# Two samples' worth of output rows per matmul tile: 64x128 row tiles in place of 64x64 tiles, and the output written over the input

## The chip, the core and the metric

The kernel runs on one core of a Trainium2 chip. The time is that of the device for one execution, in microseconds (us). TensorE multiplies, from SBUF into PSUM (8 banks of 512 fp32 columns on 128 partitions); VectorE (DVE) and ScalarE (ACT) work between PSUM and SBUF; the queues of SP and ACT issue the transfers, which 16 DMA engines carry out.

## What is computed

128 samples `x` of 64 channels by 1024 positions each get a 64x64 matrix of their own, mixed from 8 shared ones by weights that a small network computes from `cond`; the product, a bias and `x` itself are added.

```python
h = jax.nn.gelu(embedding @ W0 + b0, approximate=False)
h = jax.nn.gelu(h @ W1 + b1, approximate=False)
att = jax.nn.softmax((h @ W2 + b2) / T, axis=-1)
agg_w = jnp.einsum('bk,koi->boi', att, weight[..., 0])
agg_b = att @ bias_k
out = jnp.einsum('boi,bih->boh', agg_w, x) + agg_b[:, :, None]
return x + out
```

All of it is fp32. `x` and the output are 33.55 MB each.

## The kernel before

**Layout.** Four samples are a quad, and there are 32 quads (`QUADS`); two quads are an eighth, and there are 16 eighths (`EIGHTS`), each loaded by one transfer of 2048 KB and stored by one. On the 128 partitions of a quad stand 4 samples (`t`) by 32 channel pairs (`q`); the two channels of a pair (`r`, the parity) follow each other along the free dimension with 1024 positions each. `ring` has ten slots (`SLOTS`) of one eighth.

**Preparation** (lines 142 to 253). The small network gives `att`; line 301 mixes the 64x64 matrices with 32x32 tiles into PSUM, and lines 177 and 250 bring them to `blocks`. For each quad, input parity `ri` and output parity `ro`, `blocks` holds on the 64 partitions of two samples a 64x64 block: the two samples' 32x32 matrices on its diagonal. The identity is added in there, which makes the residual part of the product. `bias_mixed` (line 239) holds the bias of each output row.

**Matmul stage** (lines 315 to 336). An eighth is worked off in two passes, one for each output parity `ro`. In a pass four 64x64 tiles are in use at once: two row halves `i` (samples 0 and 1, samples 2 and 3) and two quads `j`, with the output of tile (i, j) on the PSUM partitions of half `i ^ j`. A pass fills four of PSUM's eight banks; the next uses the other four. Each product is the sum of two matmuls, for `ri` 0 and 1, each 512 positions wide, and a pass has 16 of them by the program. Each fp32 matmul shows as two weight loads and two matmuls in the profile, hence 1024 records at line 331 for 512 in the program. TensorE waits ahead of pass `ro` of eighth n for the adds of the same pass of eighth n-1 (line 321).

**Adds.** As soon as a pass is done, VectorE adds the bias to the rows of quad `j` = 0, which stand on their own partitions, in one instruction of 128x1024 (line 259), and ScalarE does the same for quad `j` = 1, whose halves stand crossed, in two of 64x1024 (line 188). Both write to the slot ahead of the one that holds the input (`out_slot(n)` is `(n - 1) % SLOTS`). When both passes are through, ScalarE's queue issues the store (line 193).

**Order of transfers.** SP issues the loads. Nine go out without a wait on a store; load n, for n of 9 and over, waits until store n-9 has landed (line 128).

Of the kernel before, what the change touches and what calls it, by code (L numbers as in the profile page):

```python
# [5 lines left out]
def cond_resid_kernel(nc, x, cond, w0, b0, w1, b1, w2, b2, weight, bias_k, out):  # L6

    fp32 = mybir.dt.float32
    ALU = mybir.AluOpType
# [3 lines left out]
    B, C, H = x.shape  # L13
# [14 lines left out]
    assert TG * B == BANK and TR * SETS == NB and 2 * 2 * HB == NB and SETS * TR * TG == Q  # L28
# [7 lines left out]
    with ctx:  # L36
# [7 lines left out]
        ring = sb("ring", [P, SLOTS, 2, 2 * H])  # L44
# [30 lines left out]
        bias_mixed = sb("bias_mixed", [P, 2, 2, EIGHTS])  # L75
# [26 lines left out]
        multiplied = sem("multiplied")  # L102
        straight_added, crossed_added = sem("straight_added"), sem("crossed_added")
# [3 lines left out]
        def mixed_weights(crossed, ro):  # L107

            return (psum[:, crossed * TR * BANK:(crossed + 1) * TR * BANK]
                    .rearrange("p (m e n) -> p e n m", e=2, n=QUADS)[:, ro, :, :])  # L110

        def block_places(crossed, ro, u):
            return blocks[:, :, ro ^ crossed, ro, u, :]

        def out_rows(ro, j):

            return psum[:, (2 * ro + j) * H:(2 * ro + j + 1) * H]

        def out_slot(n):
            return (n - 1) % SLOTS  # L120

        @block.sync
        def _(sp):
            for n in range(EIGHTS):
                if n >= SLOTS - 1:

                    before = n - (SLOTS - 1)
                    sp.wait_ge(stored[before % SLOTS], 16 * (before // SLOTS + 1))
                if n == 0:

                    sp.dma_start(ring[:, 0, 0, :], x_eights[0, :, 0, :]).then_inc(first_quad_in, 16)
                    sp.dma_start(w1_sb[:], w1).then_inc(w1_in, 16)
                    sp.dma_start(w2_sb[:], w2).then_inc(w2_in, 16)
                    sp.dma_start(ring[:, 0, 1, :], x_eights[0, :, 1, :]).then_inc(x_in[0], 16)
                else:
                    sp.dma_start(ring[:, n % SLOTS, :, :], x_eights[n]).then_inc(x_in[n % SLOTS], 16)
# [17 lines left out]
        def _(act):  # L154
# [20 lines left out]
            for ro in range(2):  # L175
                for u in range(2):
                    last = nc.scalar.activation(block_places(1, ro, u), mixed_weights(1, ro), ACT.Identity,  # L177
                                                scale=sample_mask[:, u:u + 1])
# [3 lines left out]
            for n in range(EIGHTS):  # L182

                for ro in range(2):
                    act.wait_ge(multiplied, 2 * n + ro + 1)
                    for half in range(2):
                        here, there = slice(half * C, (half + 1) * C), slice((1 - half) * C, (2 - half) * C)
                        last = nc.scalar.activation(ring[there, out_slot(n), 1, ro * H:(ro + 1) * H], out_rows(ro, 1)[here, :],  # L188
                                                    ACT.Identity, bias=bias_mixed[here, ro, 1, n:n + 1])
                    last.then_inc(crossed_added, 1)  # L190
                act.wait_ge(straight_added, 2 * n + 2)
                act.wait_ge(crossed_added, 2 * n + 2)
                act.dma_start(out_eights[n], ring[:, out_slot(n), :, :]).then_inc(stored[n % SLOTS], 16)
# [4 lines left out]
        def _(dve):  # L198
# [37 lines left out]
            for j in range(2):  # L236
                for w in range(T):
                    rows = slice((w ^ 2 * j) * Q, (w ^ 2 * j) * Q + Q)
                    last = nc.vector.tensor_copy(bias_mixed[rows, :, j, :],  # L239
                                                 bias_ps[rows, :, :].rearrange("p r (n j w) -> p j w r n", j=2, w=T)  # L240
                                                 [:, j, w, :, :])
# [5 lines left out]
            for ro in range(2):  # L247
                for u in range(2):
                    eye = sample_eyes[:, u:u + 1, :].to_broadcast([P, QUADS, Q])
                    last = nc.vector.scalar_tensor_tensor(  # L250
                        out=block_places(0, ro, u), in0=mixed_weights(0, ro), scalar=sample_mask[:, u:u + 1], in1=eye,
                        op0=ALU.mult, op1=ALU.add)
# [3 lines left out]
            for n in range(EIGHTS):  # L256
                for ro in range(2):
                    dve.wait_ge(multiplied, 2 * n + ro + 1)
                    nc.vector.tensor_scalar(ring[:, out_slot(n), 0, ro * H:(ro + 1) * H], out_rows(ro, 0),  # L259
                                            bias_mixed[:, ro, 0, n:n + 1], None, ALU.add).then_inc(straight_added, 1)  # L260

        @block.tensor
        def _(pe):
# [51 lines left out]
            for n in range(EIGHTS):  # L315
                if n == 0:
                    pe.wait_ge(first_quad_in, 16)
                pe.wait_ge(x_in[n % SLOTS], 16 * (n // SLOTS + 1))
                for ro in range(2):
# [16 lines left out]
                    last.then_inc(multiplied, 1)  # L336
# [24 lines left out]
```

## Time and profile before

| | us |
|---|---|
| median of 3 runs (lowest, highest) | 167.04 (166.72, 167.07) |
| profiled execution | 166.78 |
| its span, first to last instruction | 164.9 |
| busy in it: TensorE matmul / ScalarE / VectorE | 123.8 / 78.6 / 50.4 |

The granted TensorE clock was 0.936 of full speed on the mean. A strip in the rows below has one digit for each of 40 slices of the span, about 4.1 us each, in tenths of busy time. A DMA share is the mean busy share of the 16 engines, and can read slightly over 1.

### The profile page before, as it was taken

What the parts mean: (1) busy time and instruction counts of PE and PEld (TensorE: products, weight loads), DVE (VectorE), ACT (ScalarE), POOL (GpSimd) and SP (SyncE); (2) the same over time, 40 slices, a digit from 0 to 9 for tenths busy, and PEclk for the clock granted to TensorE, in tenths of its full rate; (3) what the DMA queues carried; (4) which work ended last, traced back from release to release, by engine and by line L of the source; (5) the groups of instructions that cost most, each with busy time, mean ns of one, the idle gap of its engine ahead of it and who ended that gap; (6) DMA issues with size and microseconds to landing.
All of it is one profiled execution on the core that took longest, in us unless ns stands there. A gap on an engine that the chain in (4) does not pass through costs nothing.

```text
span 164.9 us, 2865 instructions
## 1 busy us (share of the span) xinstructions
PE 123.8 (75%) x1298; PEld 49.8 (30%) x1298; DVE 50.4 (31%) x55; ACT 78.6 (48%) x74; POOL 1.6 (1%) x9
## 2 busy tenths in 40 slices
PE   0469434999999999999999999999999997000000
PEld 0247321333333333333333333333333332000000
DVE  2015830044333443334433344333433334000000
ACT  0350045077755776557765577655776567300000
POOL 1020000000000000000000000000000000000000
PEclk9999999999999999999999999999999999955555
DMA  5999999999999999999999999999999999999993
GB/s 167 401 389 427 415 421 423 419 421 415 431 423 427 421 429 427 427 423 427 421 427 427 425 423 429 427 419 431 423 429 423 429 419 431 425 429 427 429 427 139
DMA packets 9473, 67.62 MB, mean 410 GB/s; under 512 B 756, under 2 KB 1270, under 8 KB 1270
## 3 DMA queue, kind: packets, MB, share of 16 engines
q1 hardware_dynamic: 4656, 33.63, 49.3%
q10 hardware_dynamic: 4806, 33.82, 48.8%
q8 instruction: 10, 0.16, 0.4%
q14 instruction: 1, 0.01, 0.0%
HBM read 33.89 MB, written 33.55 MB: 409 GB/s over the span
## 4 chain that ended last, share of the span: by engine, by line
PE 74%; issue 5%; DMA 3%; ACT 3%; ACTq 1%; DVE 0%
PE psum L331 68%; PE psum L301 3%; DMA b_sb<-in_L_cond_b_dram 3%; ACT ring L188 1%; ACT L170 1%; PE psum L288 1%; PE psum L270 0%; PE psum L276 0%; PE psum L272 0%; PE psum L274 0%; PE psum L283 0%; ACTq L156 0%; ACTq L155 0%; ACT exps L170 0%; DVE att L223 0%
## 5 line engine op out<-in xcount | busy, mean ns | idle before, releaser
L331 PE MATMUL psum<-ring,blocks 64*64 64x512 f32 x1024 | 112.0, 597 | 4.3 <-issue 4.3
L188 ACT ACTIVATE ring<-psum,bias_mixed 64x1024 f32<-64x1024 f32 x64 | 71.0, 1109 | 43.4 <-PE psum L331 43.0
L259 DVE TENSOR_SCALAR ring<-psum,bias_mixed 128x1024 f32<-128x1024 f32 x32 | 41.1, 1284 | 77.3 <-PE psum L331 77.3
L331 PEld LDWEIGHTS psum<-ring,blocks 64*64 64x64 f32 x1024 | 41.1, 135 | 74.8 <-issue 74.8
L177 ACT ACTIVATE blocks<-psum,sample_mask 128x1024 f32<-128x1024 f32 x4 | 4.1, 1115 | 11.2 <-PE psum L301 11.2
L301 PE MATMUL psum<-att_blocks,wturned 32*32 32x128 f32 x256 | 5.6, 414 | 2.9 <-issue 2.9
L301 PEld LDWEIGHTS psum<-att_blocks,wturned 32*32 32x32 f32 x256 | 4.4, 135 | 3.9 <-issue 3.4
L250 DVE SCALAR_TENSOR_TENSOR blocks<-psum,sample_mask,sample_eyes 128x1024 f32<-128x1024 f32 x4 | 4.9, 1278 | 1.2 <-PE psum L301 1.2
L266 PE MATMUL psum<-identity,cond_sb 128*128 128x128 f32 x1 | 0.5, 473 | 6.2 <-DMA cond_sb<-in_cond_dram 6.2
L165 ACT ACT_TABLE_LOAD x1 | 1.3, 1283 | 4.1 <-issue 4.1
L266 PEld LDWEIGHTS psum<-identity,cond_sb 128*128 128x128 f32 x1 | 0.2, 183 | 6.2 <-DMA cond_sb<-in_cond_dram 6.2
L239 DVE COPY bias_mixed<-psum 32x32 f32<-32x32 f32 x8 | 1.5, 187 | 0.8 <-PE psum L288 0.7
L165 ACT ACTIVATE h_t<-psum 128x128 f32<-128x128 f32 x1 | 0.3, 277 | 3.0 <-PE psum L272 3.0
L283 PE MATMUL psum<-identity,att 128*128 128x128 f32 x1 | 0.5, 477 | 1.5 <-DVE att L223 1.5
L215 DVE COPY cond_t<-psum 128x128 f32<-128x128 f32 x1 | 0.3, 292 | 4.1 <-PE psum L266 4.1
L288 PE MATMUL psum<-att_t,bias_wide 8*128 8x128 f32 x4 | 1.2, 456 | 0.4 <-DVE att_t L227 0.4
L218 DVE TENSOR_REDUCE neg_max<-psum 128x1 f32<-128x8 f32 x1 | 0.2, 167 | 3.9 <-PE psum L280 3.9
L170 ACT ACT_TABLE_LOAD x1 | 1.3, 1283 | 0.0
L288 PEld LDWEIGHTS psum<-att_t,bias_wide 8*128 8x128 f32 x4 | 0.9, 318 | 0.7 <-DVE att_t L227 0.7
L270 PE MATMUL psum<-ones,b_sb 1*128 1x128 f32 x2 | 0.8, 498 | 0.2 <-DMA b_sb<-in_L_cond_b_dram 0.2
L167 ACT ACTIVATE h_t<-psum 128x128 f32<-128x128 f32 x1 | 0.3, 278 | 1.2 <-PE psum L276 1.2
L272 PE MATMUL psum<-cond_t,w_sb 128*128 128x128 f32 x2 | 0.8, 502 | 0.0
(30 smaller groups left out, 10.9 us busy)
## 6 DMA issues: line engine op xcount, KB each, us to landing
out_dram<-ring ACTq DMA_DIRECT2D x16, 2048.0 KB, 27.8
ring<-in_x_dram SPq DMA_DIRECT2D x15, 2048.0 KB, 16.4
ring<-in_x_dram SPq DMA_DIRECT2D x2, 1024.0 KB, 6.2
wsets<-in_L_cond_weight_dram ACTq DMA_DIRECT2D x1, 128.0 KB, 7.8
cond_sb<-in_cond_dram ACTq DMA_DIRECT2D x1, 64.0 KB, 5.4
w_sb<-in_L_cond_W_dram SPq DMA_DIRECT2D x1, 64.0 KB
w_sb<-in_L_cond_W_dram ACTq DMA_DIRECT2D x1, 64.0 KB
b_sb<-in_L_cond_b_dram ACTq DMA_DIRECT2D x2, 0.5 KB
```

The costliest lines, as they stand in the source:

```text
L165: nc.scalar.activation(h1_t[:], h1_ps, ACT.Gelu).then_inc(h1_ready, 1)
L170: nc.scalar.activation(exps[:], logits_ps, ACT.Exp, bias=neg_max[:], accum_out=exp_sum[:]).then_inc(exps_ready, 1)
L177: last = nc.scalar.activation(block_places(1, ro, u), mixed_weights(1, ro), ACT.Identity, scale=sample_mask[:, u:u + 1])
L188: last = nc.scalar.activation(ring[there, out_slot(n), 1, ro * H:(ro + 1) * H], out_rows(ro, 1)[here, :], ACT.Identity, bias=bias_mixed[he ...
L239: last = nc.vector.tensor_copy(bias_mixed[rows, :, j, :], bias_ps[rows, :, :].rearrange("p r (n j w) -> p j w r n", j=2, w=T) [:, j, w, :, :])
L250: last = nc.vector.scalar_tensor_tensor(out=block_places(0, ro, u), in0=mixed_weights(0, ro), scalar=sample_mask[:, u:u + 1], in1=eye, op0 ...
L259: nc.vector.tensor_scalar(ring[:, out_slot(n), 0, ro * H:(ro + 1) * H], out_rows(ro, 0), bias_mixed[:, ro, 0, n:n + 1], None, ALU.add).the ...
L270: nc.tensor.matmul(h1_ps, b0_sb[:], ones[:], start=True, stop=False)
L272: nc.tensor.matmul(h1_ps, w0_sb[:], cond_t[:], start=False, stop=True).then_inc(h1_summed, 1)
L288: last = nc.tensor.matmul(bias_ps[:, r, :], bias_wide[:, r, :, :].rearrange("k t q -> k (t q)"), att_t[:], start=True, stop=True)
L301: last = nc.tensor.matmul(places[w * Q:(w + 1) * Q, :, :], wturned[rows, s, ro, ro ^ crossed, :], att_blocks[rows, w, :, :].rearrange("p g ...
L331: last = nc.tensor.matmul(out_rows(ro, j)[half * C:(half + 1) * C, b * BANK:(b + 1) * BANK], blocks[rows, 2 * n + j, ri, ro, :, :].rearran ...
```

## The change

TensorE now works quad by quad. A tile is 64 rows by 128 columns: the moving operand is one parity of two samples, and the weights hold both output parities of these two samples side by side. Two such tiles are in use at once, one for each row half `i`, each with two banks of its own (`k`). The matmul count falls from 512 to 256 in the program. The first summand of row half 1 is parity 1, and that of half 0 is parity 0 (`a ^ i`). For this, and for the outputs, the columns of the upper samples (`i` = 1) are swapped: their even output rows come out on the upper 64 partitions and their odd ones on the lower, where it is the other way round for the lower samples. So even rows stand on their own partitions for all samples, and odd ones on the other half's. VectorE adds the even rows, ScalarE the odd rows, each in two instructions of 64x1024 per quad, and both write over the input of the quad in its own slot (`place`). Load n waits for store n-10, and TensorE waits before quad g for the adds of quad g-2.

```diff
-    assert TG * B == BANK and TR * SETS == NB and 2 * 2 * HB == NB and SETS * TR * TG == Q
+    PAIR = 2
+    assert TG * B == BANK and TR * SETS == NB and PAIR * 2 * HB == NB and SETS * TR * TG == Q
...
-        ring = sb("ring", [P, SLOTS, 2, 2 * H])
+        ring = sb("ring", [P, SLOTS, 2, 2, H])
...
-        bias_mixed = sb("bias_mixed", [P, 2, 2, EIGHTS])
+        bias_mixed = sb("bias_mixed", [P, 2, QUADS])
...
-        def out_rows(ro, j):
-
-            return psum[:, (2 * ro + j) * H:(2 * ro + j + 1) * H]
-
-        def out_slot(n):
-            return (n - 1) % SLOTS
+                    .rearrange("p (m e n) -> p e n m", e=2, n=QUADS)[:, e, :, :])
+
+        def block_places(crossed, e, u):
+            return blocks[:, :, e ^ crossed, e, u, :]
+
+        def half(i):
+            return slice(i * C, (i + 1) * C)
+
+        def out_columns(g, i, e):
+
+            k = g % PAIR * 2 + i
+            return psum[half(e), k * H:(k + 1) * H]
+
+        def slot(n):
+            return ring[:, n % SLOTS, :, :, :].rearrange("p j r h -> p j (r h)")
+
+        def place(g, i, r):
+
+            return ring[half(i), g // 2 % SLOTS, g % 2, r, :]
...
             for n in range(EIGHTS):
-                if n >= SLOTS - 1:
-
-                    before = n - (SLOTS - 1)
-                    sp.wait_ge(stored[before % SLOTS], 16 * (before // SLOTS + 1))
+                if n >= SLOTS:
+                    sp.wait_ge(stored[n % SLOTS], 16 * (n // SLOTS))
...
                 else:
-                    sp.dma_start(ring[:, n % SLOTS, :, :], x_eights[n]).then_inc(x_in[n % SLOTS], 16)
+                    sp.dma_start(slot(n), x_eights[n]).then_inc(x_in[n % SLOTS], 16)
...
-                for ro in range(2):
-                    act.wait_ge(multiplied, 2 * n + ro + 1)
-                    for half in range(2):
-                        here, there = slice(half * C, (half + 1) * C), slice((1 - half) * C, (2 - half) * C)
-                        last = nc.scalar.activation(ring[there, out_slot(n), 1, ro * H:(ro + 1) * H], out_rows(ro, 1)[here, :],
-                                                    ACT.Identity, bias=bias_mixed[here, ro, 1, n:n + 1])
+                for g in range(2 * n, 2 * n + 2):
+                    act.wait_ge(multiplied, g + 1)
+                    for i in range(2):
+                        last = nc.scalar.activation(place(g, i, 1), out_columns(g, i, 1 - i), ACT.Identity,
+                                                    bias=bias_mixed[half(1 - i), 1, g:g + 1])
                     last.then_inc(crossed_added, 1)
...
-                act.dma_start(out_eights[n], ring[:, out_slot(n), :, :]).then_inc(stored[n % SLOTS], 16)
+                act.dma_start(out_eights[n], slot(n)).then_inc(stored[n % SLOTS], 16)
...
-            for j in range(2):
+            for r in range(2):
                 for w in range(T):
-                    rows = slice((w ^ 2 * j) * Q, (w ^ 2 * j) * Q + Q)
-                    last = nc.vector.tensor_copy(bias_mixed[rows, :, j, :],
-                                                 bias_ps[rows, :, :].rearrange("p r (n j w) -> p j w r n", j=2, w=T)
-                                                 [:, j, w, :, :])
+                    rows = slice(w * Q, (w + 1) * Q)
+                    last = nc.vector.tensor_copy(bias_mixed[rows, r, :],
+                                                 bias_ps[rows, r, :].rearrange("p (g t) -> p t g", t=T)[:, w ^ 2 * r, :])
...
-            for n in range(EIGHTS):
-                for ro in range(2):
-                    dve.wait_ge(multiplied, 2 * n + ro + 1)
-                    nc.vector.tensor_scalar(ring[:, out_slot(n), 0, ro * H:(ro + 1) * H], out_rows(ro, 0),
-                                            bias_mixed[:, ro, 0, n:n + 1], None, ALU.add).then_inc(straight_added, 1)
+            for g in range(QUADS):
+                dve.wait_ge(multiplied, g + 1)
+                for i in range(2):
+                    last = nc.vector.tensor_scalar(place(g, i, 0), out_columns(g, i, i), bias_mixed[half(i), 0, g:g + 1], None,
+                                                   ALU.add)
+                last.then_inc(straight_added, 1)
...
-                                      .rearrange("p (g s e n) -> p s e g n", s=SETS, e=2, n=QUADS)[:, s, ro, :, :])
+                                      .rearrange("p (g s e n) -> p s e g n", s=SETS, e=2, n=QUADS)[:, s, :, :, :])
                             for w in range(T):
-                                last = nc.tensor.matmul(places[w * Q:(w + 1) * Q, :, :],
+                                last = nc.tensor.matmul(places[w * Q:(w + 1) * Q, ro ^ w // 2, :, :],
                                                         wturned[rows, s, ro, ro ^ crossed, :],
                                                         att_blocks[rows, w, :, :].rearrange("p g n -> p (g n)"),
...
-            for n in range(EIGHTS):
-                if n == 0:
+            for g in range(QUADS):
+                if g == 0:
                     pe.wait_ge(first_quad_in, 16)
-                pe.wait_ge(x_in[n % SLOTS], 16 * (n // SLOTS + 1))
-                for ro in range(2):
-                    if n:
-                        pe.wait_ge(straight_added, 2 * (n - 1) + ro + 1)
-                        pe.wait_ge(crossed_added, 2 * (n - 1) + ro + 1)
-                    for step in range(HB):
-                        for ri in range(2):
-
-                            for i in range(2):
-                                for j in range(2):
-                                    b = step ^ i
-                                    half = i ^ j
-                                    rows = slice(i * C, (i + 1) * C)
-                                    last = nc.tensor.matmul(
-                                        out_rows(ro, j)[half * C:(half + 1) * C, b * BANK:(b + 1) * BANK],
-                                        blocks[rows, 2 * n + j, ri, ro, :, :].rearrange("p u q -> p (u q)"),
-                                        ring[rows, n % SLOTS, j, ri * H + b * BANK:ri * H + (b + 1) * BANK],
-                                        start=ri == 0, stop=ri == 1)
-                    last.then_inc(multiplied, 1)
+                else:
+                    pe.wait_ge(x_in[g // 2 % SLOTS], 16 * (g // 2 // SLOTS + 1))
+                if g >= PAIR:
+                    pe.wait_ge(straight_added, g - PAIR + 1)
+                    pe.wait_ge(crossed_added, g - PAIR + 1)
+                for b in range(HB):
+                    for a in range(2):
+
+                        for i in range(2):
+                            k = g % PAIR * 2 + i
+                            last = nc.tensor.matmul(psum[:, k * H + b * BANK:k * H + (b + 1) * BANK],
+                                                    blocks[half(i), g, a, :, :, :].rearrange("p e u q -> p (e u q)"),
+                                                    ring[half(i), g // 2 % SLOTS, g % 2, a ^ i, b * BANK:(b + 1) * BANK],
+                                                    start=a == 0, stop=a == 1)
+                last.then_inc(multiplied, 1)
```

TensorE, from the first matmul of the stage on. The names are those of tiles (out<-in), the waits those of semaphores: `x_in` counts a slot's load, `straight_added` VectorE's adds, `crossed_added` ScalarE's. Before:

```order
L331 MATMUL psum<-ring,blocks 64x512 [waits first_quad_in,x_in0,blocks_cross,blocks_same]
L331 MATMUL psum<-ring,blocks 64x512 x31
L331 MATMUL psum<-ring,blocks 64x512 [waits crossed_added,straight_added,x_in1]
L331 MATMUL psum<-ring,blocks 64x512 x15
L331 MATMUL psum<-ring,blocks 64x512 [waits crossed_added,straight_added]
```

and in the changed kernel:

```order
L336 MATMUL psum<-ring,blocks 128x512 [waits first_quad_in,blocks_cross,blocks_same]
L336 MATMUL psum<-ring,blocks 128x512 x7
L336 MATMUL psum<-ring,blocks 128x512 [waits x_in0]
L336 MATMUL psum<-ring,blocks 128x512 x7
L336 MATMUL psum<-ring,blocks 128x512 [waits crossed_added,straight_added,x_in1]
L336 MATMUL psum<-ring,blocks 128x512 x7
```

A unit between two waits is now 8 matmuls with an output of 128 partitions in place of 16 with 64; the waits for adds stay the same, and that for a slot's load stands ahead of both of its quads. VectorE, from the last step of the preparation on, before:

```order
L250 SCALAR_TENSOR_TENSOR blocks<-psum,sample_mask,sample_eyes 128x32x32 [waits same_mixed,sample_eyes_ready]
L250 SCALAR_TENSOR_TENSOR blocks<-psum,sample_mask,sample_eyes 128x32x32 x3
L259 TENSOR_SCALAR ring<-psum,bias_mixed 128x1024 [waits multiplied,bias_ready]
L259 TENSOR_SCALAR ring<-psum,bias_mixed 128x1024 [waits multiplied] x31
L36 UNCONDITIONAL_BRANCH
```

and in the changed kernel:

```order
L257 SCALAR_TENSOR_TENSOR blocks<-psum,sample_mask,sample_eyes 128x32x32 [waits same_mixed,sample_eyes_ready]
L257 SCALAR_TENSOR_TENSOR blocks<-psum,sample_mask,sample_eyes 128x32x32 x3
L266 TENSOR_SCALAR ring<-psum,bias_mixed 64x1024 [waits multiplied,bias_ready]
L266 TENSOR_SCALAR ring<-psum,bias_mixed 64x1024
L266 TENSOR_SCALAR ring<-psum,bias_mixed 64x1024 [waits multiplied]
L266 TENSOR_SCALAR ring<-psum,bias_mixed 64x1024
```

Each wait is now followed by two adds on 64 partitions where one on 128 stood. ScalarE's adds and stores stand in the same order as before.

## Rows read from the trace of the kernel before

**Rows 1.** The page: span, busy us by engine, and strips of 40 slices.

```profile
span 164.9 us, 2865 instructions
PE 123.8 (75%) x1298; PEld 49.8 (30%) x1298; DVE 50.4 (31%) x55; ACT 78.6 (48%) x74; POOL 1.6 (1%) x9
...
PE   0469434999999999999999999999999997000000
...
DMA  5999999999999999999999999999999999999993
GB/s 167 401 389 427 415 421 423 419 421 415 431 423 427 421 429 427 427 423 427 421 427 427 425 423 429 427 419 431 423 429 423 429 419 431 425 429 427 429 427 139
```

**Rows 2.** Stretches: us, busy by engine, granted clock, DMA share, GB/s.

```profile
4.00:6.00 2.00, 0.00 (x0) 0.00 (x0) 0.00 (x0) 1.28 (x1) 0.00 (x0) 1.00 1.05 380
...
22.80:27.10 4.30, 0.02 (x2) 0.00 (x0) 0.00 (x0) 4.13 (x4) 0.00 (x0) 1.00 1.02 419
...
80.00:90.00 10.00, 10.00 (x96) 3.65 (x92) 3.85 (x3) 6.66 (x6) 0.00 (x0) 1.00 1.01 426
...
150.00:155.00 5.00, 0.00 (x0) 0.00 (x0) 0.00 (x0) 0.00 (x0) 0.00 (x0) 0.50 1.01 428
```

**Rows 3.** The page on DMA: all packets, and the queue of instructions.

```profile
DMA packets 9473, 67.62 MB, mean 410 GB/s; under 512 B 756, under 2 KB 1270, under 8 KB 1270
...
q8 instruction: 10, 0.16, 0.4%
```

**Rows 4.** Stretches at the end of the span (columns as in rows 2).

```profile
160.50:161.00 0.50, 0.00 (x0) 0.00 (x0) 0.00 (x0) 0.00 (x0) 0.00 (x0) 0.50 1.04 442
161.00:161.50 0.50, 0.00 (x0) 0.00 (x0) 0.00 (x0) 0.00 (x0) 0.00 (x0) 0.50 0.74 311
...
163.50:164.00 0.50, 0.00 (x0) 0.00 (x0) 0.00 (x0) 0.00 (x0) 0.00 (x0) 0.50 0.08 33
164.00:164.90 0.90, 0.00 (x0) 0.00 (x0) 0.00 (x0) 0.00 (x0) 0.00 (x0) 0.50 0.00 0
```

**Rows 5.** Chain that ended last, the matmul stage: start us, us, what.

```profile
27.16 112.07 PE psum L331 x1024
```

**Rows 6.** Timeline, issues of stores, first and last of 16: start us, us.

```profile
38.56 0.42 ACTq L193 DMA_DIRECT2D out_dram<-ring  x1
...
141.56 0.38 ACTq L193 DMA_DIRECT2D out_dram<-ring  x1
```

**Rows 7.** Groups by line: shapes, count, busy us, mean ns, idle before.

```profile
L331 PE MATMUL psum<-ring,blocks 64*64 64x512 f32 x1024 | 112.0, 597 | 4.3 <-issue 4.3
L188 ACT ACTIVATE ring<-psum,bias_mixed 64x1024 f32<-64x1024 f32 x64 | 71.0, 1109 | 43.4 <-PE psum L331 43.0
L331 PEld LDWEIGHTS psum<-ring,blocks 64*64 64x64 f32 x1024 | 41.1, 135 | 74.8 <-issue 74.8
L259 DVE TENSOR_SCALAR ring<-psum,bias_mixed 128x1024 f32<-128x1024 f32 x32 | 41.1, 1284 | 77.3 <-PE psum L331 77.3
...
L177 ACT ACTIVATE blocks<-psum,sample_mask 128x1024 f32<-128x1024 f32 x4 | 4.1, 1115 | 11.2 <-PE psum L301 11.2
```

**Rows 8.** Timeline of one pass: start us, us, instructions, idle before in brackets.

```profile
79.77 8.77 PE L331 MATMUL psum<-ring,blocks 64*64 64x512 f32 x80
80.20 0.16 PEld L331 LDWEIGHTS psum<-ring,blocks 64*64 64x64 f32 x4 [0.27 <-issue]
80.63 0.16 PEld L331 LDWEIGHTS psum<-ring,blocks 64*64 64x64 f32 x4 [0.27 <-issue]
80.88 2.23 ACT L188 ACTIVATE ring<-psum,bias_mixed 64x1024 f32<-64x1024 f32 x2 [1.20 <-PE psum L331]
...
84.31 2.23 ACT L188 ACTIVATE ring<-psum,bias_mixed 64x1024 f32<-64x1024 f32 x2 [1.20 <-PE psum L331]
```

**Rows 9.** Line 288: duration ns min/median/max, first and last start us.

```profile
L288 PEld LDWEIGHTS psum<-att_t,bias_wide x4: 283/328/333, 13.2 to 13.8; 8*128 8x128 f32 x4
```

**Rows 10.** SP's queue: who waited for whom, us in total, times, longest.

```profile
SPq L136 <- DMA out_dram<-ring: 86.9, 7, 30.5
```

**Rows 11.** Transfers by line: count, KB each, median us from issue to landing.

```profile
out_dram<-ring ACTq DMA_DIRECT2D x16, 2048.0 KB, 27.8
```

More of the change, by code:

```diff
@@ L105, in cond_resid_kernel, with mixed_weights @@
         block = ctx.enter_context(nc.Block())
-        def mixed_weights(crossed, ro):
+        def mixed_weights(crossed, e):
             return (psum[:, crossed * TR * BANK:(crossed + 1) * TR * BANK]
-                    .rearrange("p (m e n) -> p e n m", e=2, n=QUADS)[:, ro, :, :])
-        def block_places(crossed, ro, u):
-            return blocks[:, :, ro ^ crossed, ro, u, :]
-        def out_rows(ro, j):
-            return psum[:, (2 * ro + j) * H:(2 * ro + j + 1) * H]
-        def out_slot(n):
-            return (n - 1) % SLOTS
+                    .rearrange("p (m e n) -> p e n m", e=2, n=QUADS)[:, e, :, :])
[10 more added lines that the diff above has]
+            return ring[half(i), g // 2 % SLOTS, g % 2, r, :]
         @block.sync
@@ L124, in _ @@
             for n in range(EIGHTS):
-                if n >= SLOTS - 1:
-                    before = n - (SLOTS - 1)
-                    sp.wait_ge(stored[before % SLOTS], 16 * (before // SLOTS + 1))
+                if n >= SLOTS:
+                    sp.wait_ge(stored[n % SLOTS], 16 * (n // SLOTS))
                 if n == 0:
-                    sp.dma_start(ring[:, 0, 0, :], x_eights[0, :, 0, :]).then_inc(first_quad_in, 16)
+                    sp.dma_start(slot(0)[:, 0, :], x_eights[0, :, 0, :]).then_inc(first_quad_in, 16)
                     sp.dma_start(w1_sb[:], w1).then_inc(w1_in, 16)
                     sp.dma_start(w2_sb[:], w2).then_inc(w2_in, 16)
-                    sp.dma_start(ring[:, 0, 1, :], x_eights[0, :, 1, :]).then_inc(x_in[0], 16)
+                    sp.dma_start(slot(0)[:, 1, :], x_eights[0, :, 1, :]).then_inc(x_in[0], 16)
                 else:
-                    sp.dma_start(ring[:, n % SLOTS, :, :], x_eights[n]).then_inc(x_in[n % SLOTS], 16)
+                    sp.dma_start(slot(n), x_eights[n]).then_inc(x_in[n % SLOTS], 16)
         @block.gpsimd
@@ L174, in _ @@
             act.wait_ge(cross_mixed, 1)
-            for ro in range(2):
+            for e in range(2):
                 for u in range(2):
-                    last = nc.scalar.activation(block_places(1, ro, u), mixed_weights(1, ro), ACT.Identity,
+                    last = nc.scalar.activation(block_places(1, e, u), mixed_weights(1, e), ACT.Identity,
                                                 scale=sample_mask[:, u:u + 1])
@@ L246, in _ @@
             dve.wait_ge(same_mixed, 1)
-            for ro in range(2):
+            for e in range(2):
                 for u in range(2):
@@ L250, in _ @@
                     last = nc.vector.scalar_tensor_tensor(
-                        out=block_places(0, ro, u), in0=mixed_weights(0, ro), scalar=sample_mask[:, u:u + 1], in1=eye,
+                        out=block_places(0, e, u), in0=mixed_weights(0, e), scalar=sample_mask[:, u:u + 1], in1=eye,
                         op0=ALU.mult, op1=ALU.add)
@@ L255, in _ @@
             dve.wait_ge(bias_ready, 1)
-            for n in range(EIGHTS):
-                for ro in range(2):
-                    dve.wait_ge(multiplied, 2 * n + ro + 1)
-                    nc.vector.tensor_scalar(ring[:, out_slot(n), 0, ro * H:(ro + 1) * H], out_rows(ro, 0),
-                                            bias_mixed[:, ro, 0, n:n + 1], None, ALU.add).then_inc(straight_added, 1)
+            for g in range(QUADS):
[4 more added lines that the diff above has]
+                last.then_inc(straight_added, 1)
         @block.tensor
@@ L314, in _ @@
             pe.wait_ge(blocks_cross, 1)
-            for n in range(EIGHTS):
-                if n == 0:
+            for g in range(QUADS):
+                if g == 0:
                     pe.wait_ge(first_quad_in, 16)
-                pe.wait_ge(x_in[n % SLOTS], 16 * (n // SLOTS + 1))
-                for ro in range(2):
-                    if n:
-                        pe.wait_ge(straight_added, 2 * (n - 1) + ro + 1)
-                        pe.wait_ge(crossed_added, 2 * (n - 1) + ro + 1)
-                    for step in range(HB):
-                        for ri in range(2):
-                            for i in range(2):
-                                for j in range(2):
-                                    b = step ^ i
-                                    half = i ^ j
-                                    rows = slice(i * C, (i + 1) * C)
-                                    last = nc.tensor.matmul(
-                                        out_rows(ro, j)[half * C:(half + 1) * C, b * BANK:(b + 1) * BANK],
-                                        blocks[rows, 2 * n + j, ri, ro, :, :].rearrange("p u q -> p (u q)"),
-                                        ring[rows, n % SLOTS, j, ri * H + b * BANK:ri * H + (b + 1) * BANK],
-                                        start=ri == 0, stop=ri == 1)
-                    last.then_inc(multiplied, 1)
+                else:
[12 more added lines that the diff above has]
+                last.then_inc(multiplied, 1)
 _INS = ["x", "cond_128", "L0_cond_W0", "L0_cond_b0", "L0_cond_W1", "L0_cond_b1", "L0_cond_W2", "L0_cond_b2",
```

## The prediction, made before the changed kernel ran

> **What bounds the kernel now.** I read the strips of the page first. TensorE's strip is at 9 for nearly two thirds of the span, and so is the DMA strip from the second slice to the last but one; TensorE's work is over in slice 34, and DMA goes on for six slices more [rows 1]. Of two resources that both look full, the one that is still running at the end is the one to price. The stretches say the same in numbers: with TensorE idle and only loads in flight the 16 DMA engines move 419 GB/s at a share of 1.01, in mid kernel, with TensorE busy without a gap and loads and stores mixed, 426 GB/s, and at the end, with stores alone, 428 GB/s [rows 2]. TensorE's traffic takes nothing visible from DMA. What is moved is 67.62 MB [rows 3].
>
> The span in terms of DMA: 4.0 us until all engines are full (the stretch from 4.00 is the first at full share [rows 2]), full until 161.0, that is 157.0 us, then a ragged end of 3.0 us in which the share falls from 1.04 to 0.08 over six half-microsecond stretches, and 0.9 us with nothing moving [rows 4]: 4.0 + 157.0 + 3.0 + 0.9 = 164.9 us. The profiled execution took 166.78 us, 1.88 us more than its span, and lies 0.26 us under the median of 167.04.
>
> The chain of waits puts 68% on TensorE because it takes each step back through whoever issued, and the last store was issued by an engine that waited for TensorE. The matmul stage runs from 27.16 for 112.07 us [rows 5]; the last store is issued at 141.56 [rows 6], but DMA still has 161.0 - 141.56 = 19.4 us at full share before it. At 428 GB/s one store of 2048 KB (2.10 MB) takes 4.9 us, so about 14.5 us of other stores stand ahead of it. **TensorE has 14.5 us of slack.** It is shared out over 256 groups of matmuls (1024 records, four at a time [rows 7]): a group may last 0.057 us longer than today before the end moves.
>
> **Matmuls.** Before, a group is four 64x64 tiles: in mid stage four weight loads start together every 0.43 us, take 0.16 us together, and TensorE shows no gap [rows 8]. The change halves the instructions, 1024 records to 512, since a moving block of 64 rows now meets 128 weight columns at once; a group is then two 64x128 tiles that stream 512 columns. As the stream length rules a group (0.16 us of loads fit in 0.43), I take 256 groups at 0.43 = 110 us, as before: gain zero, loss zero. The cost not in the trace is that of loading 128 columns into a 64-row tile. Bounds: from below, the four loads of a group in 0.16 us, the same weights in total; from above, the 128-column loads of the preparation, 0.333 us each [rows 9]. Even 0.333 us fits under 0.43 if the two tiles load side by side, as the 64x64 loads do in both row halves; and one after the other at the average pace of the four loads at line 288, where four start within 0.6 us (13.2 to 13.8), that is 0.2 us each, two take 0.40 us and still fit. I take "hidden".
>
> In the same rows the loads of all four tiles go on beside streaming matmuls of the same tiles. The Trainium skill ("TensorE: Matmul & The Clock Gate", Part 3: Packing small matmuls) says a weight load overlaps running matmuls only if it is for another row group. By that rule a group of the kernel before would last 0.43 + 0.16 us; its row shows 0.43, so the trace speaks against the rule here, and I keep it as the first rival.
>
> **Adds.** VectorE's one 128x1024 add per pass (1284 ns) becomes two of 64x1024, ScalarE keeps two of 64x1024 (1109 ns) [rows 7]. VectorE's price for 64 partitions isn't in the trace; time follows columns on ScalarE, where 128x1024 took 1115 ns against 1109 for 64x1024 [rows 7]. So the bounds are half of 1284 and the whole, and I take the whole: 2 x 1284 = 2.57 us per quad. TensorE waits at quad g for the adds of g-2 while it works through g-1, 3.43 us (80.88 to 84.31 [rows 8]); 2.57 leaves 0.86 us, and ScalarE's 2.23 us leaves 1.20. Both are hidden; a store goes out 2.57 - 2.23 = 0.34 us later, under the 14.5 us of slack. If this cover were gone (adds over 3.43 us), the end would move only beyond 3.43 + 14.5/31 = 3.9 us per quad.
>
> **In place.** Load n now waits for store n-10 instead of n-9, so ten loads rather than nine are free at the start and one wait of seven goes [rows 10]. SP has nothing behind that wait but loads. Since the first store is issued at 38.56 [rows 6] and nine loads at 4.9 us need until about 47, DMA had no hole there, and a tenth load adds none and fills none: zero. Later a store is always queued (27.8 us from issue to landing, against 4.9 alone [rows 11]). The preparation (lines 239 and 301) keeps its counts and sizes, only places change: zero.
>
> **What is left: instruction traffic.** Queue q8 carries instructions: 10 packets, 0.16 MB, 0.4% of the 16 engines' time, 0.66 us of span or 1.05 us of one engine per packet [rows 3]. 0.16 MB over TensorE's 2596 instructions (1298 matmul and 1298 load records [rows 1]) are some 62 bytes each. The change takes away 512 matmul and 512 load records; 1024/2596 of ten packets are four. Spread evenly that is 4 x 1.05/16 = 0.26 us. But a packet delays one engine, and the end is that of the last one; the ragged end of 3.0 us is the sign of uneven engines. From below: zero, if the last engine had none of the four. From above: four tenths of the 3.0 us, 1.2 us, if the unevenness is all fetches. I take 0.5 us, between the even share and the upper end, nearer the even share. **Sum:** 166.78 - 0.5 = 166.3 for the profiled execution, and 167.04 - 0.5 = 166.5 for the median, 0.3% under.
>
> **Rivals.** (1) Weight loads are exposed, slower. The mechanism: a tile can't be reloaded while its own or its neighbour's matmul streams. It decides from 0.057 us of exposure per group on. With 0.16 us a group is 0.59 us, 256 x 0.16 = 41 us more, less 14.5 of slack: 193. With two loads of 0.333 one after the other, 0.67 us a group, 256 x 0.24 = 61 - 14.5: 213. Against it stands the gapless mid stage [rows 8]. Chance 0.06, around 200. (2) The two tiles don't stream side by side: 256 x 0.43 = 110 us more, 262 us. The four tiles do, in both halves; 0.02. (3) The fetches don't matter for the last engine: 166.8 to 167.2. For it speaks that nothing else in the kernel's traffic changes; chance 0.38. (4) The engines become more uneven: with fewer fetches, those left fall on an engine already behind; one packet of 1.05 us on the last engine gives 168.1, half of it 167.6; 0.07. (5) The change does not do what it says: it halves the instructions as written, so only its concurrency can fail, which is (2).
>
> **How the numbers follow.** Forecast, fetches off the last engine, 166.0 to 166.7 and down to 165.8: 0.47. Rival 3: 0.38; rivals 1, 2 and 4: 0.15. The range takes in the upper bound of the saving, 167.04 - 1.2 = 165.8, and above rival 3 and the half packet of rival 4, 167.6; rivals 1 and 2 (0.08) and the far half of 4 are left out. A difference of about 0.2% (0.33 us) is what this measurement can tell from none: faster 0.47, same 0.38, slower 0.15.
>
> **What would show it.** Right: weight loads in pairs every 0.43 us, matmul stage near 112 us, last store issued near 142, mid-kernel DMA still 425 to 427 GB/s, q8 down to 6 packets, and the fall of the DMA share at the end shorter than 3.0 us. Wrong: a group over 0.487 us (rival 1), idle DMA anywhere between 4 and 160 us, VectorE's adds as releaser of TensorE, or six packets with the ragged end unchanged (rival 3).

## The result, and the profile after

| | before | changed |
|---|---|---|
| median of 5 runs (lowest, highest), us | 167.01 (166.72, 167.07) | 165.53 (165.38, 165.97) |
| profiled execution / its span, us | 166.78 / 164.9 | 165.53 / 163.7 |

The ratio is that of the means, 0.9924, 95% interval 0.9905 to 0.9944: faster by 0.8%, 1.27 us, with 0.94 to 1.59 us in the interval (the medians differ by 1.48). The granted clock of the five executions lay between 0.907 and 0.938, and their times don't go with it. Faster had been forecast, by 0.5 us; the range went down to 165.8, and the time lies below it.

The page of the changed kernel, on the counts [rows 1, 3]:

```profile
span 163.7 us, 1872 instructions
...
PE 124.3 (76%) x786; PEld 62.1 (38%) x786; DVE 91.4 (56%) x87; ACT 78.6 (48%) x74; POOL 1.6 (1%) x9
...
q8 instruction: 6, 0.10, 0.2%
```

TensorE has 1572 records where it had 2596, and queue q8 carries six packets of instructions where it had ten. TensorE is as busy as before; VectorE is busy for 91.4 us where it was for 50.4. Groups by line [rows 7]:

```profile
L336 PE MATMUL psum<-ring,blocks 64*128 64x512 f32 x512 | 112.9, 601 | 4.3 <-issue 4.3
L266 DVE TENSOR_SCALAR ring<-psum,bias_mixed 64x1024 f32<-64x1024 f32 x64 | 82.1, 1284 | 38.1 <-PE psum L336 37.6
...
L336 PEld LDWEIGHTS psum<-ring,blocks 64*128 64x128 f32 x512 | 53.7, 191 | 63.1 <-issue 63.1
```

A 64x1024 add costs VectorE 1284 ns, as much as one of 128x1024 did, and a weight load of 128 columns 191 ns against 135 for 64. A quad in mid stage, in order of time [rows 8]:

```profile
79.79 8.76 PE L336 MATMUL psum<-ring,blocks 64*128 64x512 f32 x40
80.22 0.21 PEld L336 LDWEIGHTS psum<-ring,blocks 64*128 64x128 f32 x2 [0.22 <-issue]
...
80.65 0.20 PEld L336 LDWEIGHTS psum<-ring,blocks 64*128 64x128 f32 x2 [0.22 <-issue]
...
81.29 2.23 ACT L196 ACTIVATE ring<-psum,bias_mixed 64x1024 f32<-64x1024 f32 x2 [1.20 <-PE psum L336]
81.29 2.58 DVE L266 TENSOR_SCALAR ring<-psum,bias_mixed 64x1024 f32<-64x1024 f32 x2 [0.85 <-PE psum L336]
...
84.72 2.23 ACT L196 ACTIVATE ring<-psum,bias_mixed 64x1024 f32<-64x1024 f32 x2 [1.20 <-PE psum L336]
```

Two loads start side by side every 0.43 us and are done in 0.20, the matmuls have no gap, and a quad takes 3.43 us. VectorE is left 0.85 us of it. The chain of waits [rows 5], and then the first and the last store in the timeline [rows 6]:

```profile
26.71 112.93 PE psum L336 x512
```

```profile
39.27 0.42 ACTq L201 DMA_DIRECT2D out_dram<-ring  x1
...
142.27 0.38 ACTq L201 DMA_DIRECT2D out_dram<-ring  x1
```

The last store is issued 0.7 us later than before, and yet the kernel ends 1.2 us earlier. The stretches in mid kernel and at the end [rows 2, 4] show where:

```profile
80.00:90.00 10.00, 10.00 (x48) 4.72 (x46) 7.40 (x7) 6.35 (x7) 0.00 (x0) 1.00 1.01 425
...
160.50:161.00 0.50, 0.00 (x0) 0.00 (x0) 0.00 (x0) 0.00 (x0) 0.00 (x0) 0.50 0.85 360
161.00:161.50 0.50, 0.00 (x0) 0.00 (x0) 0.00 (x0) 0.00 (x0) 0.00 (x0) 0.50 0.90 377
161.50:162.00 0.50, 0.00 (x0) 0.00 (x0) 0.00 (x0) 0.00 (x0) 0.00 (x0) 0.50 0.43 180
162.00:162.50 0.50, 0.00 (x0) 0.00 (x0) 0.00 (x0) 0.00 (x0) 0.00 (x0) 0.50 0.39 164
162.50:163.00 0.50, 0.00 (x0) 0.00 (x0) 0.00 (x0) 0.00 (x0) 0.00 (x0) 0.50 0.08 33
163.00:163.70 0.70, 0.00 (x0) 0.00 (x0) 0.00 (x0) 0.00 (x0) 0.00 (x0) 0.50 0.00 0
```

In mid kernel DMA moves 425 GB/s, against 426. Its share is still 0.85 and 0.90 in the two steps up to 161.5, where it was 1.04 and 0.74 before. But the last data move by 163.0 instead of 164.0, and 0.7 us follow without traffic instead of 0.9: 1.0 + 0.2 = 1.2 us, the whole difference of the spans. (The steps are 0.5 us wide; in the single packets of the traces the last one starts at 162.91 instead of 164.11, 1.2 us too.) The gain lies in the ragged end.

### The profile page after: what moved, and what is told of

It is laid out like the page before. It is cut to its first block, busy times and chain, and to the rows that moved or that the text cites. A ratio compares the mean times of both kernels' runs of the same rounds, so it can differ in the third digit from the quotient of the medians.

```text
span 163.7 us, 1872 instructions
## 1 busy us (share of the span) xinstructions
PE 124.3 (76%) x786; PEld 62.1 (38%) x786; DVE 91.4 (56%) x87; ACT 78.6 (48%) x74; POOL 1.6 (1%) x9
## 4 chain that ended last, share of the span: by engine, by line
PE 75%; issue 5%; DMA 3%; DVE 1%; ACT 1%; DVEq 1%; ACTq 1%
PE psum L336 69%; PE psum L309 3%; DMA b_sb<-in_L_cond_b_dram 3%; DVEq L38 1%; ACT L179 1%; DVE ring L266 1%; PE psum L296 1%; PE psum L278 0%; PE psum L284 0%; PE psum L280 0%; PE psum L282 0%; PE psum L291 0%; ACTq L165 0%; ACTq L164 0%; ACT exps L179 0%
## 5 line engine op out<-in xcount | busy, mean ns | idle before, releaser
L336 PE MATMUL psum<-ring,blocks 64*128 64x512 f32 x512 | 112.9, 601 | 4.3 <-issue 4.3
L266 DVE TENSOR_SCALAR ring<-psum,bias_mixed 64x1024 f32<-64x1024 f32 x64 | 82.1, 1284 | 38.1 <-PE psum L336 37.6
L336 PEld LDWEIGHTS psum<-ring,blocks 64*128 64x128 f32 x512 | 53.7, 191 | 63.1 <-issue 63.1
L186 ACT ACTIVATE blocks<-psum,sample_mask 128x1024 f32<-128x1024 f32 x4 | 4.1, 1115 | 10.8 <-PE psum L309 10.8
```

The lines of the kernel that those rows point to most:

```text
L186: last = nc.scalar.activation(block_places(1, e, u), mixed_weights(1, e), ACT.Identity, scale=sample_mask[:, u:u + 1])
L266: last = nc.vector.tensor_scalar(place(g, i, 0), out_columns(g, i, i), bias_mixed[half(i), 0, g:g + 1], None, ALU.add)
L336: last = nc.tensor.matmul(psum[:, k * H + b * BANK:k * H + (b + 1) * BANK], blocks[half(i), g, a, :, :, :].rearrange("p e u q -> p (e u q) ...
```

## The experiments

Theory A: each packet of instructions holds up one of the 16 DMA engines, and the end is that of the engine that is last. Rival B: the tenth load ahead, or the write in place. Rival C: `x` is read from SBUF once instead of twice, which relieves DMA. Rival D: TensorE is the bound, as the chain of waits has it. The ratios below are to the kernel before, run on the same chip (medians of 166.75 to 166.89).

**e1, 64x64 tiles in the changed kernel.**

```diff
-    last = nc.tensor.matmul(psum[:, k * H + b * BANK:...],
-                            blocks[half(i), g, a, :, :, :]..., ring[...])
+    for e in range(2):
+        last = nc.tensor.matmul(psum[half(e), k * H + b * BANK:...],
+                                blocks[half(i), g, a, e, :, :]..., ring[...])
```

> The changed kernel with each 64x128 matmul written as two 64x64 matmuls on the same rows, quad by quad, swapped columns and output in place kept; so TensorE has 2596 records again in place of 1572. Theory A, instruction fetches: q8 carries 10 packets in place of 6, the ragged end of DMA is about 3 us again and the time is that of the kernel before, 166.7 to 167.1. Rival B, the tenth load ahead or the write in place: 165.5, as with the changed kernel. Rival C, the moving operand read once instead of twice from SBUF relieves DMA: 166.7 to 167.1 too, but then the DMA rate in mid kernel is lower than in the changed kernel, and the next run tells it from A.

Measured: 166.80 us, ratio 1.0004 (0.9989 to 1.0019). From its page:

```profile
PE 124.6 (76%) x1298; PEld 49.5 (30%) x1298; DVE 91.4 (55%) x87; ACT 78.6 (48%) x74; POOL 1.7 (1%) x9
...
q8 instruction: 10, 0.16, 0.4%
```

The whole gain goes with the tile's width; swapped columns, VectorE's 64 adds and the write in place are kept and bring nothing by themselves. A and C stand, B falls. From 60 to 140 us DMA moves 425 GB/s here and 427 in the changed kernel, a lower rate as C would have it.

**e2, 1024 memsets on idle GpSimd.**

```diff
+            for k in range(1024):
+                nc.gpsimd.memset(scratch[:, k:k + 1], 0.0)
```

> The changed kernel with 1024 memsets of 128x1 to an unused tensor on GpSimd, which is idle after 12 us and on which nothing waits. TensorE's part is untouched. Theory A: 1024 more instructions are about four more packets of instructions, 10 in all, and the time goes up by 0.3 us (even share) to 1.5 us, to 165.8 to 167.0. Rivals B and C: nothing that DMA or TensorE does for the data changes, 165.5. If GpSimd's instructions don't come through DMA, the packet count stays at 6 and so does the time, and the run tells nothing on A.

Measured: 168.91 us, ratio 1.0126 (1.0108 to 1.0144), 3.4 us over the changed kernel. From its page:

```profile
q8 instruction: 6, 0.10, 0.2%
q14 instruction: 10, 0.08, 0.1%
```

and the stretches at its end:

```profile
163.00:163.50 0.50, 0.00 (x0) 0.00 (x0) 0.00 (x0) 0.00 (x0) 0.00 (x0) 0.50 0.04 16
163.50:164.00 0.50, 0.00 (x0) 0.00 (x0) 0.00 (x0) 0.00 (x0) 0.00 (x0) 0.50 0.08 33
...
165.50:166.00 0.50, 0.00 (x0) 0.00 (x0) 0.00 (x0) 0.00 (x0) 0.00 (x0) 0.50 0.08 33
```

The instructions came through another queue, q14, with 8 KB packets: ten, where the changed kernel has two. All but one of the engines are done where they were before, by about 163; the 3 us behind that run at a share of 0.04 to 0.08, which is that of one engine in sixteen (0.06). What it still moves is data. From 163.1 us on all traffic is in q10, which carries the stores:

```profile
DMA packets 11, 0.08 MB, mean 23 GB/s; under 512 B 1, under 2 KB 1, under 8 KB 1
...
q10 hardware_dynamic: 11, 0.08, 5.5%
```

These are ten data packets of 8 KB, one every 0.3 us, and one of 4 bytes that closes the store. So one engine was some 3 us behind with its part of the stores and ended alone. Eight packets cost 3.4 us, 0.43 each, which is more than their own time: 0.1% of 16 engines' 167 us is 2.7 us for ten, about 0.3 each by these rounded figures. Where the rest comes from isn't shown. The time lies above the 167.0 us that I had as the upper end, and it is the clearest sight of A: nothing waits for GpSimd, and DMA moves 420 GB/s from 12 to 50 us, while the memsets run, against 423 in the changed kernel. That lower rate is worth some 0.3 us, not 3.4.

**e3, nine loads ahead again.**

```diff
-                if n >= SLOTS:
-                    sp.wait_ge(stored[n % SLOTS], 16 * (n // SLOTS))
+                if n >= SLOTS - 1:
+                    before = n - (SLOTS - 1)
+                    sp.wait_ge(stored[before % SLOTS], 16 * (before // SLOTS + 1))
```

> The changed kernel with one load fewer ahead: load n waits for store n-9 again. Theory A: no change, 165.5, since a transfer is always queued. Rival B (tenth load ahead is the gain): back to 166.8.

Measured: 165.39 us, ratio 0.9907 (0.9890 to 0.9923). The tenth load is worth nothing here; with e1, this settles B.

**e4, TensorE starts 9 us late.**

```diff
                     pe.wait_ge(first_quad_in, 16)
+                    pe.wait_ge(x_in[5], 16)
```

> The changed kernel with TensorE's first product held back until the load of eighth 5 has landed, at 35.8 us by the changed kernel's trace in place of 26.7: the whole matmul stage and all stores start about 9 us later. DMA as the bound, with some 14 us of slack in the stores queued ahead of the last: 165.5, no change. TensorE as the bound (the chain of waits puts 69% on its products): 165.5 + 9 = 174.6.

Measured: 165.77 us, ratio 0.9940 (0.9922 to 0.9959). Its chain has the matmul stage at

```profile
35.78 112.41 PE psum L337 x512
```

9.1 us later than in the changed kernel. The interval overlaps that of the changed kernel: at most some tenths of 9 us reach the end. D falls.

**e5, 1024 waits on TensorE that touch no data.**

```diff
+    for _ in range(8):
+        pe.wait_ge(blocks_same, 1)
     last = nc.tensor.matmul(psum[:, k * H + b * BANK:...
```

Eight waits by the program are four instructions in the profile, 1024 for the 256 products.

> The changed kernel with 1024 more instructions on TensorE that touch no data: ahead of each of the 256 products, four waits on a semaphore that has long been reached. Theory A (instruction traffic): q8 has 10 packets again, the matmul stage may stretch into its slack, and the time is that of the 64x64 kernels, 166.6 to 167.1, though every matmul is a 64x128 one and x is read once. Rival C (reading x from SBUF twice costs DMA): 165.5. If the waits cost more than the slack of some 14 us, the last store is issued after 157 us, and the run tells nothing on A.

Measured: 166.86 us, ratio 0.9997 (0.9984 to 1.0011). Its group by line, the last store in its timeline, and its queue of instructions:

```profile
L338 PE MATMUL psum<-ring,blocks 64*128 64x512 f32 x512 | 123.2, 624 | 4.3 <-ACT blocks L186 4.3
```

```profile
153.05 0.38 ACTq L201 DMA_DIRECT2D out_dram<-ring  x1
```

```profile
q8 instruction: 10, 0.16, 0.4%
```

The matmuls are the wide ones and `x` is read once, so C has nothing to explain the loss of the whole gain with; ten packets are enough for it. The DMA rate from 60 to 140 us is 425 GB/s as in e1, so that goes with the packets too. C falls. The matmul stage became 10.3 us longer and the last store 10.8 us later, but e1, with ten packets and a stage of the old length, took the same 166.8: the stretch was free.

**e6, 64x64 tiles for the odd quads alone** (the edit of e1 under `if g % 2:`).

> 64x64 tiles for the odd quads only, 64x128 for the even: 2084 records on TensorE, half way between the kernels. Theory A with an even share per packet: q8 has 8 packets and the time is half way, 166.1 to 166.2. Theory A with uneven engines: the end is decided by which engine gets two packets, so it may stand at either end: 165.5 if none does, 166.8 if one does. Cost of switching between tilings 32 times: hidden by the slack in either case.

Measured: 166.03 us, ratio 0.9950 (0.9932 to 0.9967), eight packets: half way. With a switch between the tilings at every quad, a quad took about 3.6 us in place of 3.43 (last store issued at 147.4), which the slack hides.

**e7 and e8, TensorE starts 14 and 19 us late** (the edit of e4 with `x_in[6]` and `x_in[7]`).

> TensorE's first product held back until eighth 6 has landed, near 40.8 us: 14 us late. The last store is then issued near 156.4, and one store takes 4.9 us of the time up to the end of full DMA at some 161.2. So this is the edge of the slack that I worked out: 165.5 to 166.3. If the slack is smaller than worked out, the time goes up by the difference.

> The same with eighth 7, near 45.8 us: 19 us late. Now the ten loads end near 53 and the first store is issued near 58.4, so DMA should stand idle for about 5 us there, and the time should go up by about 5, to 170.5. A kernel with no bound on DMA would show 165.5 + 19 = 184.6.

Measured: 169.38 us (ratio 1.0142, 1.0115 to 1.0169) and 174.50 us (1.0444, 1.0408 to 1.0480), both beyond what I expected, by 3 to 4 us. Stretches of e7 after its first store, issued at 53.16:

```profile
53.00:56.00 3.00, 3.00 (x18) 1.44 (x16) 2.13 (x3) 2.01 (x2) 0.00 (x0) 1.00 0.86 358
56.00:60.00 4.00, 4.00 (x22) 1.97 (x20) 3.13 (x3) 2.42 (x3) 0.00 (x0) 1.00 0.82 336
60.00:70.00 10.00, 10.00 (x48) 4.74 (x46) 7.41 (x6) 6.65 (x6) 0.00 (x0) 1.00 0.91 341
```

and of e8, whose first store is issued at 58.52:

```profile
53.00:56.00 3.00, 3.00 (x16) 1.44 (x14) 2.21 (x3) 1.84 (x3) 0.00 (x0) 1.00 0.25 104
56.00:60.00 4.00, 4.00 (x22) 1.86 (x19) 3.13 (x3) 2.79 (x3) 0.00 (x0) 1.00 0.16 66
60.00:64.00 4.00, 4.00 (x22) 1.99 (x20) 3.13 (x3) 2.77 (x4) 0.00 (x0) 1.00 1.03 426
64.00:70.00 6.00, 6.00 (x32) 2.87 (x30) 4.27 (x5) 3.58 (x4) 0.00 (x0) 1.00 0.70 203
```

The ten loads end near 53, and load 10 needs a store that has landed. Until the two streams overlap there is only one store every 6.87 us for DMA, which needs 4.9 for it. Against 425 GB/s, e7 moves 3 x 0.16 + 4 x 0.21 + 10 x 0.20 = 3.3 us less in these rows, and e8 3 x 0.76 + 4 x 0.84 + 6 x 0.52 = 8.8 us; they are 3.9 and 9.0 us slower than the changed kernel. So a late start has less room, between 9 and 14 us, than a stage that grows longer: the hole is in front, not at the end.

**e9, the second summand of each product left out** (`for a in range(1)`, `start=True, stop=True`).

> The changed kernel without the second summand of each product (input parities 1 of the lower and 0 of the upper samples are left out), so 1060 records on TensorE and about 4 packets of instructions, and TensorE's stage half as long. Theory A with the even share: 165.5 - 2 x 1/16 = 165.4. Theory A with the last engine deciding: with 6 packets in the changed kernel no engine seems to have had two, and one packet still makes an engine the last, so the end stays: 165.2 to 165.5. TensorE as a bound: 165.5 - 56 = 110. More stores are queued earlier, with no effect, since DMA is full anyway.

Measured: 165.36 us, ratio 0.9912 (0.9895 to 0.9928), with four packets and TensorE's stage at 74.3 us busy. Halving TensorE's products brings 0.2 us beyond the change, which lies within the intervals. Between six packets and four the end does not move measurably.

**e10, 512 memsets on GpSimd.**

> Half the memsets on GpSimd, 512 instead of 1024. With 1024 the queue q14 carried 10 packets of 8 KB in place of 2 and the end went up by 3.4 us, with the share of DMA trailing off at a fifteenth to a twentieth, as one engine's would. If these packets all fall on one engine, 512 give half: q14 6 packets, 165.5 + 1.7 = 167.2, less some tenths if that engine is not the last one without them. If it was the memsets' use of SBUF or of GpSimd's port, the mid-kernel DMA rate falls while they run.

Measured: 166.67 us, ratio 0.9988 (0.9975 to 1.0001); q14 has six packets. Four packets cost 1.1 us where eight cost 3.4. I had expected 1.7, less some tenths if the engine concerned isn't the last without them. With both runs on one line a packet costs (3.4 - 1.1)/4 = 0.57 us, less 1.1 us that this engine would have been ahead of the last one; two points can't prove the line. Between the two profiled executions the last engine ends 1.9 us apart (164.43 and 166.29), 0.46 a packet. The direction is as in e2, and again fifteen engines are done by 163.0. The rate while the memsets run (12 to 50 us) is 420 GB/s as in e2, so the memsets' use of SBUF does not explain the difference between the two. This run also started its stores 6 us late, told below.

**e11 and e12, waits on TensorE in the kernel before**, 1024 and 512 of them.

```diff
+    for _ in range(4):      # e12: range(2)
+        pe.wait_ge(blocks_same, 1)
     last = nc.tensor.matmul(
```

> The kernel before with 1024 more instructions on TensorE (two waits long reached ahead of each of the 512 products), 3620 in all, so 14 packets in q8. Theory A: even share 4 x 1.0/16 = 0.26 us more, last engine up to 1.5 us more: 167.1 to 168.3. If only the tiling counts (rival C): 166.8.

> The kernel before with 512 more instructions on TensorE (one wait long reached ahead of each product), 3108 in all, about 12 packets in q8; half of what the run before this one had, whose last store came too late (159.3 us) to tell of the packets. Here the last store should be issued by 152. Theory A: at least the even share, 166.8 + 0.13 = 166.9, and up to 168.1 if one of the two new packets hits the last engine. If only the tiling counts: 166.8.

Measured: e11 168.18 us, ratio 1.0080 (1.0060 to 1.0101), but its matmul stage took 129.7 us and its last store went out at 159.25, and DMA had run dry:

```profile
159.00:160.00 1.00, 0.00 (x0) 0.00 (x0) 0.00 (x0) 0.16 (x1) 0.00 (x0) 1.00 0.06 25
```

Two causes are mixed in it, so it says nothing on the packets; it is the case in which the slack is used up. e12 keeps the stage at 112.4 us and the last store at 142.21: 167.24 us, ratio 1.0025 (1.0016 to 1.0034), twelve packets. From its page, and the last stretch with traffic:

```profile
q8 instruction: 12, 0.20, 0.4%
```

```profile
164.00:164.50 0.50, 0.00 (x0) 0.00 (x0) 0.00 (x0) 0.00 (x0) 0.00 (x0) 0.50 0.08 33
```

**Taken together**, by packets of TensorE's instructions; e2, e7, e8, e10 and e11, where something else also moved the end, are left out:

| packets in q8 | kernels | ratio to before | engines' ends in one execution, mean / last, us |
|---|---|---|---|
| 4 | e9 | 0.9912 | 161.76 / 163.04 |
| 6 | changed, e3, e4 | 0.9924, 0.9907, 0.9940 | 161.99 / 162.91, 161.97 / 162.76, 162.16 / 163.04 |
| 8 | e6 | 0.9950 | 162.14 / 163.52 |
| 10 | before, e1, e5 | 1, 1.0004, 0.9997 | 162.30 / 164.11, 162.42 / 164.01, 162.40 / 164.19 |
| 12 | e12 | 1.0025 | 162.51 / 164.42 |

The last column is read from the packets of each trace: the last store closes with sixteen packets of 4 bytes, and I take them as one for each engine, as its semaphore counts sixteen.

From 6 to 10 it is 1.27 us, 0.32 us a packet; from 10 to 12 0.42 us, 0.21 a packet. An even share would be 0.066 (a packet's 1.05 us over 16 engines). The engines' mean end follows the even share: from the changed kernel to the one before it moves by 0.31 us, where four packets spread evenly are 0.26. The last engine's end moves by 1.20. From four packets to six the mean still moves, by 0.23 us, and the last does not, so e9 gains nothing. Why the last engine is so far behind the mean isn't shown. The number of packets follows that of instructions in all of these runs, so the two can't be told apart by the times alone; it is the ends of single DMA engines, in e2 above all, that put the cost on the fetching. The tile shape, the number of reads of `x`, the place of the output and the length of the matmul stage vary within rows of this table and don't show. No version here beats the changed kernel beyond its interval.

## Why the prediction was wrong, point by point

- **DMA as the bound**: right. e4 starts TensorE's stage 9 us later, e5 makes it 10 us longer, e9 leaves half of it out, and the time moves by 0.2 us (e4), by nothing beyond what e1 shows for the same packets (e5), and by -0.2 us (e9).
- **Matmuls hidden, gain zero**: right; 112.93 us against 112.07. The 64x128 loads run under the stream in both halves, 0.20 of 0.43 us. This answers rival 1, which began at 0.487 us a group. The Trainium skill ("TensorE: Matmul & The Clock Gate", Part 3: Packing small matmuls) has a load overlap running matmuls only in another row group. By it a group would have lasted 0.43 + 0.20 = 0.63 us, an estimate; the rows have 0.43, so this trace speaks against the rule here.
- **Adds**: right, and at the upper of the two bounds, 2.58 us per quad.
- **Tenth load and write in place at zero**: right (e3, e1).
- **Slack of 14.5 us**: right in kind for a longer stage (e5 used 10.8 us of it for nothing, e11 was over its end), but worked out at the end alone. For a late start the front decides, with room between 9 and 14 us (e4, e7). It entered no term of the sum.
- **Four packets of instructions fewer**: right as a count, 10 to 6, and as the only source of the gain (e1, e5).
- **Their price, "I take 0.5 us, between the even share and the upper end, nearer the even share"**: this is the step that failed. It measured 1.27 us. No row favoured the even share of 0.26 us, to which the guess leant; the ragged end [rows 4], 3.0 us long, was a row against it, since it shows that the engines don't end together, and then the last one's delay counts. The upper end, four tenths of 3.0 = 1.2 us, is what the span showed. That the two agree so closely is in part luck, as the end isn't in proportion to the packets: with four of them (e9) the last engine should have ended 1.2 us behind 161.0 by that reckoning, and it ended 2.0 behind.
- **The range**: its lower end put that upper bound of the saving on the very edge and added nothing for the spread of runs of some 0.3 us.
- **Rivals 3 and 4** (fetches off the last engine; engines more uneven): neither came. Which engine takes which packet of q8 can't be read from these rows. The engines' mean end fell as an even spread has it, and the last engine's end fell by four times as much.

## What to carry to other kernels

Where DMA is full from start to end, ask what else goes through it: instructions do. A kernel in which thousands of small instructions run under a full DMA pays for them at the end, and by the engine that is last, not by the mean: here 0.2 to 0.3 us for 256 TensorE records between six packets and twelve and nothing measurable below six, and 0.3 to 0.6 us for each 8 KB of GpSimd's. Fewer and wider instructions can be worth it even when the engine that runs them has time to spare; and the fall of the DMA share at the end, which is easily taken for a mere tail, is the place to read how uneven the engines are.

## What was not expected of the hardware

- GpSimd's 1024 small instructions went through q14 and held up a single DMA engine: 3.4 us for 64 KB, with a share of 0.04 to 0.08 at the end of e2 and fifteen of sixteen engines done 3 us earlier.
- A VectorE instruction that reads and writes SBUF stood still while GpSimd ran a row of memsets. From the timeline of e10:

```profile
11.67 6.02 POOL L163 MEMSET scratch<- 128x1 bf16 x180
...
11.88 5.76 DVE L234 TENSOR_SCALAR att<-exps,inv_sum 128x128 f32<-128x128 f32 x1
```

The same instruction takes 0.3 us in the changed kernel. Here it began 0.2 us behind the memsets and ended with them at 17.6; in e2, where it began before them, it took 0.40 us. That is the 6 us by which e10's stores start late, and by e4 (9 us late, 0.2 us slower) they cost nothing or nearly so. The Trainium skill ("SBUF — State Buffer", Who interferes with whom) has VectorE's second pair of SBUF ports shared with GpSimd under an exclusive lock; these two cases agree with it in that one engine stands while the other works, but were not made to test it. That the wait lasted through 180 memsets of 0.03 us, and not through one, no run here explains.
- VectorE needs the same 1284 ns for 64 partitions as for 128, and a weight load of 128 columns 191 ns against 135 for 64: both go by columns, the second far less than in proportion.
